# Taking row maxima off attention scores: from inside the contraction to a bf16 matmul of their own

## The chip, the cores and the metric
One core of a Trainium2 chip runs the whole program. The metric is the device time of one execution in microseconds; the figure for the kernel before is the median of three runs.

## The reference, cut to what matters
A two-layer decoder on `x` of shape (32, 128, 128). Layer 0 has a 16-head attention, a gated cross attention and a mixture of experts; layer 1 has the attention that is changed here, a cross projection and a second mixture. The attention of layer 1:

```python
NH, HD = 16, 8                      # 16 heads of 8; 4 "t" heads, 12 "s" heads
st = jnp.einsum('bthd,bshd->bths', Qt, Kt)
ss = jnp.einsum('bthd,bshd->bths', Qs, Ks)
score = jnp.concatenate([-sig * st, ss], axis=2) * SCALE
attn = jax.nn.softmax(score, axis=-1)
V = (x @ Wv).reshape(B, T, NH, HD)
ctx = jnp.einsum('bths,bshd->bthd', attn, V).reshape(B, T, D)
return ctx @ Wout + bout
```

Only the row maximum that softmax subtracts is dealt with differently. Any value per row gives the same softmax; the maximum keeps the exponentials in range.

## The kernel before, in words
The 32 sequences are worked in G = 8 groups of GB = 4, so a tile is 128 partitions by W = 4 x 128 = 512 columns, and a PSUM bank holds one such f32 tile. Everything is ordered by hand: each engine has its own instruction list, and semaphores tie them. For a group g the order is: the 16 heads of layer 0 of the next group interleaved with the experts of this one (`heads_and_experts`), the gated cross attention (`xattn`), the projections of layer 1 (`project2`), and then `attn1`, where the change is. The first projections of the next head (`first_head`) stand inside `attn1`, and the rest of layer 1 is spread into the next group's heads.

`attn1` handles 16 heads as SLOTS = 4 slots of QUADS = 4 heads. A quad r lives in partitions 32r to 32r+31, and slot n keeps, through `slot_mask`, the 8 rows of its head (`k2[n]`, written by ScalarE in `mask_k2`). TensorE runs, in this order:

- `scores2(n)`: scores in queries-by-keys form, 16 matmuls of K = 32 (four quads by four sequences), into four banks of a ring of six, `ring2`. VectorE reduces each bank to its row maxima (line 830, four reductions a slot).
- `turn_max(i)` for slots 2i and 2i+1: four transposes (line 1874) bring the maxima into bank 7. VectorE then runs `less_max(i)` (line 824): queries minus maxima, one 128x512 subtraction, written to `q2_less[i]`.
- `scores2_T(n)`: the scores again in keys-by-queries form, with `q2_less`, 16 matmuls into the ring. ScalarE takes the exponentials of the four banks (`p2`).
- `heads2(n)`: sums and weighted values, 8 recorded matmuls of 512 columns for the sums and 32 for the values.

The list is `scores2(0)`, (router of the next group), `scores2(1)`, `scores2(2)`, `turn_max(0)`, `scores2(3)`, `scores2_T(0)`, `turn_max(1)`, `scores2_T(1)`, `heads2(0)`, `scores2_T(2)`, `token_ranks`, `heads2(1)`, `scores2_T(3)`, (first head), `heads2(2)`, `heads2(3)`. The records hold two instructions for each f32 matmul, so 16 matmuls are 32 records.

How the maximum gets into the contraction: a head uses 8 of the 32 rows of its quad, so other rows are free. `mask_k2` writes `k2[n] = bank * slot_mask + max_row`, where `max_row` (columns 20 to 23 of `cols`) puts a 1 in one spare row per slot: 16, 17, 0, 1. The maxima are stored in `max2` in a 128-column layout (rest zero, cleared by GpSimd in `clear_max`), so that after the transpose each stands in the row that meets that 1:

```python
# VectorE, less_max(i)
v.tensor_tensor(q2_less[i], q2, bank[7][:], ALU.subtract).then_inc(mx2_sb, 1)
# VectorE, per slot
v.tensor_reduce(max2[n // 2][:, :, r, max_col[n]], rows(ring2[(4 * n + r) % 6]), X, ALU.max)
# ScalarE, mask_k2
fn(k2[n], bank[5][:], ACT.Identity, bias=max_row[:, n:n + 1], scale=slot_mask[:, n:n + 1])
```

A similar piece exists elsewhere, in `xattn`: `gates_parts` (lines 581 to 584) splits eight rows of f32 maxima into three bf16 parts in `m_parts` (rows 0, 32 and 64 on), and one bf16 matmul with `sel24` (-1 in the rows of a chosen maximum, 128 columns) writes minus that maximum into every row of a bank.

The last group, G-1, runs `attn1` after the first blocks of the second mixture, without router, ranks or first head.

Of the kernel before, what the change touches and what calls it, by code (L numbers as in the profile page):

```python
# [23 lines left out]
GB = 4  # L24
G = B // GB
W = GB * N
# [25 lines left out]
def decoder(nc, a, out, x5_scratch, x5T_scratch, x_sorted, y_sorted):  # L52
# [6 lines left out]
    with ExitStack() as ctx:  # L59
# [3 lines left out]
        def sem(name):  # L63
            return ctx.enter_context(nc.semaphore(name))
# [3 lines left out]
        def rows(ap, d=D):  # L68

            return ap[:, 0:GB * d].rearrange("p (b d) -> p b d", b=GB)  # L70
# [16 lines left out]
        sgn, top_rows, low_rows, ones_col = (cols[:, i:i + 1] for i in range(4))  # L87
        half_cols = cols[:, 40:72]
        head_mask1 = cols[:, 8:16]
        slot_mask, max_row = cols[:, 16:16 + SLOTS], cols[:, 16 + SLOTS:16 + 2 * SLOTS]  # L90
        rank = cols[:, 32:40]
        block_no = cols[0:1, 72:72 + BLOCKS]
        before, ones_sq = res["before"], res["ones_sq"]
# [71 lines left out]
        past, owner_f = sb("past", 1, BLOCKS, E0), sb("owner_f", 1, BLOCKS)  # L165
        owner = sb("owner", 1, BLOCKS, dtype=i32)
        v2 = work[:, 18 * W:22 * W].rearrange("p (b h w) -> p b h w", b=GB, h=H2)


        max2 = [wk[i].rearrange("p (b r c) -> p b r c", b=GB, r=QUADS) for i in (10, 12)]  # L170
        max_col = (2 * DH2, 2 * DH2 + 1, 0, 1)
        q2, k2, ctx2, rden2 = wk[0], [wk[1], wk[2], wk[3], wk[16]], hid[1], wk[17]
        q2_less = [wk[17], q2]
        with_bout, with_xb = hid[2], hid[3]
        prob2 = [wk[i] for i in (4, 5, 6, 7, 8, 9, 14, 15)]
        ring2 = [bank[i] for i in (3, 4, 0, 1, 5, 2)]
# [20 lines left out]
        fold, fold_sb, sums_inv, head_out = (sem(n) for n in ("fold", "fold_sb", "sums_inv", "head_out"))  # L197
        x_tr, x_T_sb, t_tr, t_T_sb = (sem(n) for n in ("x_tr", "x_T_sb", "t_tr", "t_T_sb"))
        attn_out, ctx_read, v2_clear = sem("attn_out"), sem("ctx_read"), sem("v2_clear")
        max2_clear = sem("max2_clear")  # L200
        half_down = sem("half_down")
        gates, gate_v, gate_a, gate_rows, gate_T, gate_aT, gate_eM = (sem(n) for n in (
            "gates", "gate_v", "gate_a", "gate_rows", "gate_T", "gate_aT", "gate_eM"))
# [158 lines left out]
        def _(dve):  # L362
# [67 lines left out]
            def decay_tables():  # L430

                sc = DH2 ** -0.5
                link(v.tensor_scalar(q_scale[:], p_sig[:, H0:H0 + 1], -sc, None, ALU.mult))
                link(v.tensor_tensor(q_scale[:], q_scale[:], top_rows, ALU.mult))
                link(v.scalar_tensor_tensor(q_scale[:], low_rows, sc, q_scale[:], ALU.mult, ALU.add))
                v.memset(v1[:], 1.0)
                v.memset(m_parts[:], 0.0)
                v.memset(tok[:], 0.0).then_inc(tables, 1)
                dve.wait_ge(par_a, 8)
                for h in range(H0):  # L440
                    last = v.scalar_tensor_tensor(wgt[:, h], dec[:, h], rnu[:, h:h + 1], wgt[:, h], ALU.mult, ALU.mult)
                link(last)
                mask_b = mask_ij[:].unsqueeze(1).broadcast_to([128, H0, N])
                link(v.scalar_tensor_tensor(bias_t[:], bias_t[:], -0.5 * DH0, mask_b, ALU.mult, ALU.add))
# [373 lines left out]

            def attn1(g, more, first_head):

                def less_max(i):

                    dve.wait_ge(mx2_T, g * 2 + i + 1)
                    v.tensor_tensor(q2_less[i], q2, bank[7][:], ALU.subtract).then_inc(mx2_sb, 1)

                dve.wait_ge(max2_clear, g + 1)
                for n in range(SLOTS):
                    dve.wait_ge(s2, g * SLOTS + n + 1)
                    for r in range(QUADS):
                        v.tensor_reduce(max2[n // 2][:, :, r, max_col[n]], rows(ring2[(4 * n + r) % 6]), X, ALU.max).then_inc(mx2, 1)  # L830
                    if n == 0 and more:
                        router_softmax(g, 1)
                    if n == 2:
                        less_max(0)
                less_max(1)
                if more:
                    router_choice(g, 1)
                v.tensor_scalar(cbc[:], csum[:].unsqueeze(2).broadcast_to([128, GB, N]), 1.0 / N, None,
                                ALU.mult).then_inc(ctx_mean, 1)
                if more:  # L840
                    dve.wait_ge(ctx_mean, g + 1)
                    context_sum()
                    sort_tokens(g, 1)
                if first_head:
                    attn0_slot(0, g, 2)
                dve.wait_ge(o2, g * SLOTS + SLOTS)
                dve.wait_ge(sums2_inv, g + 1)
                v.tensor_tensor(ctx2, bank[6][:], rden2, ALU.mult).then_inc(o2_T, 1)
# [184 lines left out]
        def _(act):  # L1033
# [12 lines left out]
            def fn(o, i, f, **k):  # L1046
                return nc.scalar.activation(o, i, f, **k)  # L1047
# [98 lines left out]
            def mask_k2(g):  # L1146

                act.wait_ge(qkv2, g * 3 + 1)
                for n in range(SLOTS):
                    fn(k2[n], bank[5][:], ACT.Identity, bias=max_row[:, n:n + 1],  # L1150
                       scale=slot_mask[:, n:n + 1]).then_inc(k2_masked, 1)

            def attn0_T(g, d):

# [214 lines left out]
        def _(pool):  # L1369
# [46 lines left out]
                q.indirect_dma_start(rows(y_back[i // GB])[:, i % GB], None, y_sorted,  # L1416
                                     bass.IndirectOffsetOnAxis(ap=slot_id[:, i:i + 1], axis=0)).then_inc(gathered, 16)

            def clear_max():

                q.memset(wk[10], 0.0)
                q.memset(wk[12], 0.0).then_inc(max2_clear, 1)

            def xattn(g, d):

                pool.wait_ge(in_ctx, tally(g, d, 32, 32))
# [13 lines left out]
                        gather(g, 2 * h - 7)  # L1440
                if d:
                    q.memset(work[:, 18 * W:22 * W], 0.0).then_inc(v2_clear, 1)
                    clear_max()
                pool.wait_ge(norm_x.out, tally(g, d, LNS, 3))
                q.tensor_tensor(moe_bias[:], tok[:],
                                res["b_sh"][:].unsqueeze(1).broadcast_to([128, GB, D]), ALU.add).then_inc(xb_done, 1)
# [63 lines left out]
            for i in range(TOPK * GB):  # L1510
                gather(G - 1, i)
            q.memset(work[:, 18 * W:22 * W], 0.0).then_inc(v2_clear, 1)
            pool.wait_ge(h_done, BLK + AHEAD)
            clear_max()
            attn1(G - 1)
            tail(G - 1, 0)

# [3 lines left out]
        def _(pe):  # L1521
            def mm(o, l, r, start=True, stop=True):
                return nc.tensor.matmul(o, l, r, start=start, stop=stop, skip_group_check=True)  # L1523
# [323 lines left out]
            def attn1(g, logits_read, more, first_head):  # L1847
# [18 lines left out]
                def turn_max(i):  # L1866

                    pe.wait_ge(mx2, g * H2 + 8 * i + 8)
                    if i == 0:
                        pe.wait_ge(rt_v, logits_read)  # L1870
                    if i == 1:
                        pe.wait_ge(mx2_sb, g * 2 + 1)
                    for b in range(GB):
                        last = nc.tensor.transpose(rows(bank[7])[:, b], max2[i][:, b].rearrange("p r c -> p (r c)"),
                                                   ident[:])
                    last.then_inc(mx2_T, 1)

                def scores2_T(n):

                    pe.wait_ge(mx2_sb, g * 2 + n // 2 + 1)  # L1880
                    pe.wait_ge(mx2, g * H2 + min(4 * n + 14, H2))
                    if n >= 1:
                        pe.wait_ge(p2, g * H2 + 4 * n - 2)
                    for b in range(GB):
                        for r in range(QUADS):
                            rr = slice(32 * r, 32 * r + 32)
                            last = mm(rows(ring2[(16 + 4 * n + r) % 6])[:, b], rows(k2[n][rr])[:, b],
                                      rows(q2_less[n // 2][rr])[:, b], start=b == 0)
                    last.then_inc(sT2, 1)

                def heads2(n):
# [212 lines left out]
def layouts(inp):  # L2104
# [31 lines left out]
    cols[:, 3], cols[:, 40:72], cols[:, 5], cols[:, 6], cols[:, 7] = 1, -0.5, 1e-5, 1, np.pi / 2  # L2136
    cols[:, 8:16] = (i[:, None] // DH1 == np.arange(H1)) * DH1 ** -0.5
    cols[:, 16:20] = i[:, None] % 32 // DH2 == np.arange(SLOTS)
    cols[:, 20:24] = i[:, None] % 32 == (2 * DH2, 2 * DH2 + 1, 0, 1)
    cols[:, 32:40] = 8 - np.arange(8)  # L2140
    cols[:, 72:] = np.arange(BLOCKS)
    e = np.arange(8)
# [63 lines left out]
```

## Time and profile before

| | |
|---|---|
| median of three runs | 2227.15 us (2220.43 to 2229.44) |
| the profiled execution | 2220.43 us, its span 2218.6 us |
| TensorE matmul busy | 83% of the span, 14,008 instructions |
| VectorE busy | 74%, 4,050 instructions |
| ScalarE busy | 51% |
| GpSimd busy | 38% |
| mean granted TensorE clock | 0.935 of full |

Busy shares are means over stages that have different limits. Times inside the profile count from the start of the span.

### The profile page before, as it was taken

To read this page: it belongs to the slowest core of one execution; us is meant where nothing else is said; L and a number is where in the kernel's file an instruction comes from. 1 tells how busy PE (TensorE), PEld (TensorE's weight loads), DVE (VectorE), ACT (ScalarE), POOL (GpSimd) and SP (SyncE) were. 2 spreads that over 40 slices of the span, in tenths; PEclk is the share of its full clock that TensorE was granted. 3 is DMA by queue.
4 is the path that set the end of the run, shared out by engine and by line. 5 is a ranking of instruction groups with operands and counts; after the bars stand their busy time and mean duration, and the time that the engine had idled before them with its cause. 6 is when DMAs were issued, how large, how long until landed. Compare 5 with 4: busy or idle time off the path is not lost.

```text
span 2218.6 us, 39588 instructions
## 1 busy us (share of the span) xinstructions
PE 1843.3 (83%) x14008; PEld 1342.8 (61%) x14008; DVE 1642.6 (74%) x4050; ACT 1122.1 (51%) x3181; POOL 851.3 (38%) x782
## 2 busy tenths in 40 slices
PE   3886588978897898888897898788898889777798
PEld 1565356855686567755685567655686567655464
DVE  7985896689947895689848994789657994735455
ACT  5562266435653556445653566446653565344443
POOL 1552464317513563327512662437422751412000
PEclk9998799979997999989997999889997999889899
DMA  4000010402040011302040012201040203323000
GB/s 152 1 1 10 13 64 6 137 11 77 1 128 14 27 60 32 110 11 77 1 133 19 22 56 80 62 23 65 6 134 14 73 4 104 113 88 120 11 15 24
DMA packets 72490, 116.55 MB, mean 53 GB/s; under 512 B 7822, under 2 KB 46870, under 8 KB 71782
## 3 DMA queue, kind: packets, MB, share of 16 engines
q1 hardware_dynamic: 66758, 100.90, 14.2%
q0 software_dynamic: 5536, 13.12, 2.0%
q8 instruction: 113, 1.85, 0.4%
q14 instruction: 83, 0.68, 0.1%
HBM read 94.66 MB, written 18.28 MB: 51 GB/s over the span
## 4 chain that ended last, share of the span: by engine, by line
DVE 40%; PE 34%; issue 13%; ACT 5%; POOL 5%; DMA 2%; SPq 1%; another core or an unknown queue 0%; DVEq 0%; POOLq 0%; ACTq 0%
PE bank L1523 32%; DVE work L519 13%; DVE bank L528 5%; DVE work L517 4%; DVE work L537 3%; ACT work L1047 3%; POOL hid L1416 2%; DVE work L830 2%; PE bank L1527 1%; DVE norm_t_st L449 1%; DVE norm_x_st L449 1%; POOL work L1396 1%; DVE acc L740 1%; DMA hid<-y_sorted,slot_id 1%; DVE negmax L539 1%
## 5 line engine op out<-in xcount | busy, mean ns | idle before, releaser
L1523 PEld LDWEIGHTS bank<-work 128*128 128x128 f32 (+2 forms) x5152 | 384.2, 198 | 171.6 <-issue 164.7
L1523 PE MATMUL bank<-work 128*128 128x128 f32 (+2 forms) x5152 | 415.5, 306 | 68.5 <-DVE work L830 29.7
L1047 ACT ACTIVATE work<-bank 128x512 f32<-128x512 f32 (+1 forms) x560 | 246.4, 519 | 230.9 <-PE bank L1523 200.1
L519 DVE TENSOR_TENSOR work<-bank,table_space 64x512 f32<-64x512 f32 x512 | 352.2, 688 | 6.8
L1384 POOL TENSOR_TENSOR work<-work 128x512 f32<-128x512 f32 x128 | 163.5, 1278 | 355.2 <-PE bank L1523 276.0
L1047 ACT ACTIVATE work<-work 128x512 f32<-128x512 f32 (+1 forms) x338 | 196.6, 618 | 119.3 <-DVE work L607 66.6
L1047 ACT ACTIVATE work<-work,negmax 128x128 f32<-128x128 f32 x512 | 199.1, 390 | 99.6 <-DVE negmax L539 99.6
L1391 POOL TENSOR_TENSOR work<-sb_ident,nrm 128x512 f32<-128x512 f32 x128 | 133.3, 1041 | 200.2 <-ACT nrm L1047 199.4
L1047 ACT ACTIVATE hid<-bank,w_ring 128x128 f32<-128x128 f32 x480 | 136.4, 370 | 128.4 <-PE bank L1523 128.3
L1523 PE MATMUL bank<-work,table_space 128*128 128x512 f32 x256 | 139.8, 628 | 66.5 <-DVE negmax L539 58.4
L517 DVE TENSOR_TENSOR work<-bank,table_space 128x512 f32<-128x512 f32 x256 | 173.6, 678 | 19.7 <-PE bank L1523 14.2
L528 DVE SCALAR_TENSOR_TENSOR bank<-table_space,nrm,bank 128x128 f32<-128x128 f32 x512 | 144.6, 350 | 38.3 <-PE bank L1523 34.6
L1523 PEld LDWEIGHTS bank<-vo,x_T 128*128 128x128 f32 x1024 | 131.5, 192 | 67.7 <-issue 42.1
L1396 POOL TENSOR_TENSOR work<-work 128x512 f32<-128x512 f32 x128 | 162.7, 1271 | 2.9 <-DVE work L519 2.9
L1523 PE MATMUL bank<-x_T,sb_wq 128*128 128x512 f32 x256 | 144.8, 648 | 15.1 <-DVE work L519 10.7
L1523 PE MATMUL bank<-vo,x_T 128*128 128x128 f32 x1024 | 136.3, 276 | 23.5 <-ACT work L1047 23.5
L1401 POOL TENSOR_TENSOR work<-work,rsum 128x512 f32<-128x512 f32 x128 | 132.9, 1041 | 53.6 <-DVE rsum L508 53.6
L1523 PE MATMUL bank<-work,w_ring 128*128 128x128 f32 x960 | 132.2, 282 | 7.2 <-DVE work L724 4.2
L1523 PE MATMUL bank<-x_T,sb_wk 128*128 128x512 f32 x256 | 133.1, 602 | 5.8 <-DVE work L519 5.8
L1047 ACT ACTIVATE bank<-bank 128x512 f32<-128x512 f32 x128 | 74.8, 584 | 122.7 <-DVE bank L531 122.7
L1523 PE MATMUL bank<-w_ring,hid 128*128 128x128 f32 x960 | 128.6, 279 | 7.8 <-ACT hid L1047 7.8
L1523 PEld LDWEIGHTS bank<-work,w_ring 128*128 128x128 f32 x960 | 118.2, 194 | 16.4 <-DVE work L724 7.9
(294 smaller groups left out, 3297.7 us busy)
## 6 DMA issues: line engine op xcount, KB each, us to landing
w_ring<-in_w_routed SPq DMA_DIRECT2D x120, 514.0 KB, 4.7
x_quad<-x_sorted SPq DMA_DIRECT2D x24, 256.0 KB, 2.9
y_sorted<-y_quad SPq DMA_DIRECT2D x24, 256.0 KB, 4.3
x_T<-in_x_T POOLq DMA_DIRECT2D x9, 256.0 KB, 3.0
x_row<-in_x_row POOLq DMA_DIRECT2D x9, 256.0 KB, 4.0
ctx_T<-in_ctx_T SPq DMA_DIRECT2D x8, 256.0 KB, 2.7
work<-in_ctx_row SPq DMA_DIRECT2D x8, 256.0 KB, 3.0
out<-act_row SPq DMA_DIRECT2D x8, 256.0 KB, 2.3
```

The costliest lines, as they stand in the source:

```text
L449: last = v.bn_stats(n.st[:, b, :], src[:, b])
L517: v.tensor_tensor(rows(wk[i]), rows(src), bc_h(cosT, s), ALU.mult)
L519: last = v.tensor_tensor(rows(wk[i + 1][o]), rows(src[p]), sinT[o, s].unsqueeze(1).broadcast_to([DH0, GB, N]), ALU.mult)
L528: last = v.scalar_tensor_tensor(M[:, b], dec_inv[:, h], nrm[:, h % 2, b:b + 1], M[:, b], ALU.mult, ALU.add)
L537: link(v.scalar_tensor_tensor(rows(wk[12]), rows(bank[4 + h % 2]), coef[:, h:h + 1], bc_h(bias_t, h), ALU.mult, ALU.add))
L830: v.tensor_reduce(max2[n // 2][:, :, r, max_col[n]], rows(ring2[(4 * n + r) % 6]), X, ALU.max).then_inc(mx2, 1)
L1047: return nc.scalar.activation(o, i, f, **k)
L1384: q.tensor_tensor(wk[4 + s % 2][:], wk[0][:], wk[1][:], ALU.add).then_inc(qk_rot, 1)
L1391: q.tensor_tensor(rows(wk[(22, 10)[h % 2]]), ident[:].unsqueeze(1).broadcast_to([128, GB, N]), nrm[:, h % 2, 4:8].unsqueeze(2).broadcast_t ...
L1396: q.tensor_tensor(wk[6 + s % 2][:], wk[2][:], wk[3][:], ALU.add).then_inc(qk_rot, 1)
L1401: q.tensor_tensor(P, P, rsum[:, h % 2, :].unsqueeze(2).broadcast_to([128, GB, N]), ALU.mult).then_inc(prob, 1)
L1523: return nc.tensor.matmul(o, l, r, start=start, stop=stop, skip_group_check=True)
```

## The change
The maxima no longer pass through the queries. `max2` becomes a small tile of 16 columns per sequence; each turn transposes 8 of them into rows 0 to 7 of bank 7. VectorE splits these 8x512 values in four linked steps into three bf16 parts (`split_max`, in place of `less_max`). `scores2_T(n)` opens each of its four banks with a bf16 matmul (K = 72, 128x512) that writes minus the maximum, and the K = 32 matmuls then add onto it with the plain `q2`. The ones in `k2` go, and so do the two GpSimd memsets of `clear_max` with the wait on them; in the last group GpSimd also no longer waits for `h_done` there. One memset of the new tile is added at the start.

```diff
-        max2 = [wk[i].rearrange("p (b r c) -> p b r c", b=GB, r=QUADS) for i in (10, 12)]
-        max_col = (2 * DH2, 2 * DH2 + 1, 0, 1)
+        max2 = sb("max2", 128, GB, SLOTS, QUADS)
+        m2_parts = [m_parts, sb("m2_parts", 72, W, dtype=bf16)]
...
+                v.memset(m2_parts[1][:], 0.0)
...
-                def less_max(i):
-
+                def split_max(i):
+
+                    P = m2_parts[i]
+                    rest_of = rden2[0:8, :]
                     dve.wait_ge(mx2_T, g * 2 + i + 1)
-                    v.tensor_tensor(q2_less[i], q2, bank[7][:], ALU.subtract).then_inc(mx2_sb, 1)
-
-                dve.wait_ge(max2_clear, g + 1)
+                    link(v.tensor_copy(P[0:8, :], bank[7][0:8, :]))
+                    link(v.tensor_tensor(rest_of, bank[7][0:8, :], P[0:8, :], ALU.subtract))
+                    link(v.tensor_copy(P[32:40, :], rest_of))
+                    v.tensor_tensor(P[64:72, :], rest_of, P[32:40, :], ALU.subtract).then_inc(mx2_sb, 1)
...
-                        v.tensor_reduce(max2[n // 2][:, :, r, max_col[n]], rows(ring2[(4 * n + r) % 6]), X, ALU.max).then_inc(mx2, 1)
+                        v.tensor_reduce(max2[:, :, n, r], rows(ring2[(4 * n + r) % 6]), X, ALU.max).then_inc(mx2, 1)
...
-                    fn(k2[n], bank[5][:], ACT.Identity, bias=max_row[:, n:n + 1],
-                       scale=slot_mask[:, n:n + 1]).then_inc(k2_masked, 1)
+                    fn(k2[n], bank[5][:], ACT.Copy, scale=slot_mask[:, n:n + 1]).then_inc(k2_masked, 1)
...
-            pool.wait_ge(h_done, BLK + AHEAD)
-            clear_max()
...
-                        last = nc.tensor.transpose(rows(bank[7])[:, b], max2[i][:, b].rearrange("p r c -> p (r c)"),
-                                                   ident[:])
+                        last = nc.tensor.transpose(rows(bank[7][0:8])[:, b],
+                                                   max2[:, b, 2 * i:2 * i + 2].rearrange("p n r -> p (n r)"), ident[:])
...
+                    for r in range(QUADS):
+                        mm(ring2[(16 + 4 * n + r) % 6][:], sel24[:, (n % 2) * 4 + r], m2_parts[n // 2][:], stop=False)
                     for b in range(GB):
                         for r in range(QUADS):
                             rr = slice(32 * r, 32 * r + 32)
-                            last = mm(rows(ring2[(16 + 4 * n + r) % 6])[:, b], rows(k2[n][rr])[:, b],
-                                      rows(q2_less[n // 2][rr])[:, b], start=b == 0)
+                            last = mm(rows(ring2[(16 + 4 * n + r) % 6])[:, b], rows(k2[n][rr])[:, b], rows(q2[rr])[:, b],
+                                      start=False)
```

## Rows read from the trace of the kernel before

**Rows 1.** The chain that ended last, within `attn1` of group 1: start us, us, what.
```profile
713.41 1.30 DVE work L830 x2
...
714.85 2.12 PE bank L1523 x32
...
716.99 1.09 ACT work L1047 x2
...
718.22 14.98 PE bank L1523 x270
```

**Rows 2.** Timeline of the same stretch: start us, us, instruction, idle time before it.
```profile
712.23 0.68 DVE L824 TENSOR_TENSOR work<-work,bank 128x512 f32<-128x512 f32 x1
713.41 2.48 DVE L830 TENSOR_REDUCE work<-bank 128x4 f32<-128x512 f32 x4 [0.51 <-PE bank L1523]
...
718.02 0.69 DVE L824 TENSOR_TENSOR work<-work,bank 128x512 f32<-128x512 f32 x1 [2.12 <-PE bank L1874]
...
720.24 1.29 PE L1523 MATMUL bank<-work,sb_ones 128*32 128x512 f32 x8
...
722.57 0.21 DVE L680 TENSOR_REDUCE picked_sum<-picked 128x8 f32<-128x32 f32 x1
...
723.44 0.41 PE L1523 MATMUL bank<-picked,sb_before 128*128 128x32 f32 x2
```

**Rows 3.** Windows of group 1's `attn1`: length, busy time by engine, granted clock.
```profile
714.00:718.00 4.00, 3.13 (x36) 2.54 (x36) 1.90 (x4) 1.01 (x3) 0.00 (x0) 0.50 0.02 4
...
722.00:727.00 5.00, 5.00 (x114) 3.86 (x110) 4.26 (x23) 2.50 (x5) 0.00 (x0) 1.00 0.22 81
```

**Rows 4.** Timeline of `xattn`, TensorE, at full clock.
```profile
673.98 0.38 PE L1523 MATMUL bank<-m_parts,sel 72*128 72x512 bf16 x1
674.20 1.05 PE L1523 MATMUL bank<-seq_T,x_quad 128*128 128x128 f32 x8
```

**Rows 5.** The same, TensorE, at half clock.
```profile
204.02 0.63 PE L1523 MATMUL bank<-m_parts,sel 72*128 72x512 bf16 x1
204.45 1.49 PE L1523 MATMUL bank<-seq_T,work 128*128 128x128 f32 x8
```

**Rows 6.** Timeline of `gates_parts`, VectorE: first and last of four.
```profile
1885.23 0.40 DVE L581 CAST m_parts<-work 8x512 bf16<-8x512 f32 x1
...
1886.83 0.68 DVE L584 TENSOR_TENSOR m_parts<-work,m_parts 8x512 bf16<-8x512 f32 x1
```

**Rows 7.** Groups of instructions by shape, whole span: busy us, mean ns | idle before.
```profile
L724 DVE COPY work<-bank 128x512 f32<-128x512 f32 x24 | 16.5, 688 | 20.6 <-PE bank L1669 19.3
...
L1523 PEld LDWEIGHTS bank<-m_parts,sel 72*128 72x128 bf16 x64 | 9.7, 151 | 0.0
...
L1421 POOL MEMSET work<- 128x512 f32 x8 | 4.3, 538 | 4.2 <-DVE w_ring L935 4.2
```

**Rows 8.** Timeline, TensorE: second transposed slot, groups 1 and 6.
```profile
718.22 2.09 PE L1523 MATMUL bank<-work 32*128 32x128 f32 x32 [0.24 <-ACT work L1047]
...
1945.89 1.27 PE L1523 MATMUL bank<-work 32*128 32x128 f32 x32 [0.24 <-ACT work L1047]
```

**Rows 9.** Timeline of the last group's `attn1`.
```profile
2065.16 0.67 DVE L824 TENSOR_TENSOR work<-work,bank 128x512 f32<-128x512 f32 x1
2065.76 2.48 DVE L830 TENSOR_REDUCE work<-bank 128x4 f32<-128x512 f32 x4
...
2067.19 1.17 PE L1523 MATMUL bank<-work 32*128 32x128 f32 x32 [1.81 <-DVE work L830]
```

**Rows 10.** Timeline of group 1 around `attn1`.
```profile
692.58 1.12 PE L1527 MATMUL bank<-sb_ident,act_row 128*128 128x128 f32 x4 [6.08 <-DVE act_row L459]
...
694.38 2.07 PE L1523 MATMUL bank<-seq_T,sb_wk 128*128 128x512 f32 x2 [0.69 <-ACT seq_T L1047]
...
700.93 1.27 POOL L1445 TENSOR_TENSOR moe_bias<-tok,sb_b_sh 128x512 f32<-128x512 f32 x1 [13.24 <-DVE tok L459]
...
728.58 1.02 PE L1523 MATMUL bank<-x_T,sb_wk 128*128 128x512 f32 x2
```

More of the change, by code:

```diff
@@ L89, in decoder @@
         head_mask1 = cols[:, 8:16]
-        slot_mask, max_row = cols[:, 16:16 + SLOTS], cols[:, 16 + SLOTS:16 + 2 * SLOTS]
+        slot_mask = cols[:, 16:16 + SLOTS]
         rank = cols[:, 32:40]
@@ L167, in decoder @@
         v2 = work[:, 18 * W:22 * W].rearrange("p (b h w) -> p b h w", b=GB, h=H2)
-        max2 = [wk[i].rearrange("p (b r c) -> p b r c", b=GB, r=QUADS) for i in (10, 12)]
-        max_col = (2 * DH2, 2 * DH2 + 1, 0, 1)
+        max2 = sb("max2", 128, GB, SLOTS, QUADS)
+        m2_parts = [m_parts, sb("m2_parts", 72, W, dtype=bf16)]
         q2, k2, ctx2, rden2 = wk[0], [wk[1], wk[2], wk[3], wk[16]], hid[1], wk[17]
-        q2_less = [wk[17], q2]
         with_bout, with_xb = hid[2], hid[3]
@@ L199, in decoder @@
         attn_out, ctx_read, v2_clear = sem("attn_out"), sem("ctx_read"), sem("v2_clear")
-        max2_clear = sem("max2_clear")
         half_down = sem("half_down")
@@ L833, in attn1 @@
                     if n == 2:
-                        less_max(0)
-                less_max(1)
+                        split_max(0)
+                split_max(1)
                 if more:
@@ L1417, in gather @@
                                      bass.IndirectOffsetOnAxis(ap=slot_id[:, i:i + 1], axis=0)).then_inc(gathered, 16)
-            def clear_max():
-                q.memset(wk[10], 0.0)
-                q.memset(wk[12], 0.0).then_inc(max2_clear, 1)
             def xattn(g, d):
@@ L1512, in _ @@
             q.memset(work[:, 18 * W:22 * W], 0.0).then_inc(v2_clear, 1)
-            pool.wait_ge(h_done, BLK + AHEAD)
-            clear_max()
             attn1(G - 1)
@@ L2138, in layouts @@
     cols[:, 16:20] = i[:, None] % 32 // DH2 == np.arange(SLOTS)
-    cols[:, 20:24] = i[:, None] % 32 == (2 * DH2, 2 * DH2 + 1, 0, 1)
     cols[:, 32:40] = 8 - np.arange(8)
```

## The prediction

> **What bounds the kernel now.** I began with the page's busy shares, TensorE 83% and VectorE 74% of the span: neither is full, so a microsecond counts only by the stage it falls in. The change lives in `attn1`, so the next view is the chain that ended last inside it, for group 1 as a pattern for groups 0 to 6. Here the reader is to see a hand-over VectorE, TensorE, ScalarE, and then TensorE alone for 14.98 us without a break [rows 1]. That unbroken piece holds `scores2_T(1)` to `heads2(3)`: whatever is added to TensorE there is added to the end. The timeline of the same stretch shows what VectorE does between [rows 2], and the windows show the clock: 0.50 of full, that is 1.2 GHz, around `scores2_T(0)`, and 2.4 GHz further on [rows 3]. Last I looked for each new operation elsewhere in the kernel; `xattn` has nearly all of them [rows 4 to 7].
>
> **Part 1: four linked VectorE steps for one subtraction, first turn.** The old subtraction runs from 712.23 to 712.91; the maxima of slot 3 begin at 713.41, held by TensorE, so there are 0.50 us of slack behind it [rows 2]. The new chain resembles `gates_parts`, which takes 1885.23 to 1887.51 = 2.28 us for its four [rows 6]. Its first step reads SBUF; the new one reads PSUM, where a copy took 0.69 against 0.40 us [rows 6, 7]. That bounds the split at 2.28 and 2.57 us; I take 2.57, as the source is PSUM. It is 1.89 longer than the 0.68 it replaces; less 0.50 of slack, the reductions of slot 3 start 1.39 later. `scores2_T(0)` waits for two of them (713.41 + 1.30, then 0.14 of issue, start 714.85 [rows 1]), so it starts 1.39 later too. Queued behind the split on VectorE are just these reductions, and TensorE has nothing else before them. Low end: 1.1. In the last group the reductions follow the subtraction without idle [rows 9], so there the whole 1.89 counts.
>
> **Part 2: the split of the second turn.** It follows the transposes behind `scores2_T(0)` and takes 2.57. `heads2(0)` waits for it, since bank 7 is reused. What hides it is `scores2_T(1)`: in the old trace `scores2_T(0)` ends at 716.97, `heads2(0)` starts at 720.24 [rows 1, 2], 3.27 later, and the new `scores2_T(1)` is longer by its own four matmuls. The split is done 1.05 + 2.57 = 3.6 after the same end. With at least 0.88 more in `scores2_T(1)` that is about 4.1 against 3.6. At full clock TensorE gets there 1.25 + 1.17 + 0.88 = 3.3 after, and the transposes take less too; so I cost it at nothing, and at 0.3 a group if the cover is too short. Late next is the router's choice on VectorE, wanted by `token_ranks`: it was ready at 722.78 for a start at 723.44 [rows 2], 0.66 of slack. VectorE comes later there by 1.39 + 1.72 + 1.89 = 5.0, TensorE by all additions before `token_ranks`, 1.39 + 1.72 + 1.04 + 0.88 = 5.0. The slack stays; nothing is added.
>
> **Part 3: sixteen bf16 matmuls a group.** In `xattn` the same shape at full clock occupies TensorE from 673.98 to 674.20, 0.22 us, though its record is 0.38 long; the rest is latency under the next matmul [rows 4]. At half clock it is 204.45 - 204.02 = 0.43 [rows 5]. Four stand at the head of each `scores2_T`:
> - slot 0 runs at half clock [rows 3]: 4 x 0.43 = 1.72. It is on the path [rows 1], since its exponentials release the next slot.
> - slot 1: before, this slot took from 1.27 to 2.09 us over the seven groups, 1.69 in the mean of the seven, because the clock rises somewhere inside it [rows 8]. At full clock a slot's 32 records take 1.17 [rows 9]. Being some 3 us later, slot 1 may run at full clock wholly: 1.17 + 0.88 - 1.69 = +0.36. If the rise moves along with it: +1.72. I take the middle, 1.04, because nothing in the trace says which.
> - slots 2 and 3 at full clock: 8 x 0.22 = 1.76, inside the unbroken piece [rows 1].
>
> A rule of the Trainium skill speaks for a higher price: "TensorE: Matmul & The Clock Gate", "The mechanism", has LDWEIGHTS overlapping matmuls in flight only when the row groups differ, and the new ones all share theirs. By that rule each pays its load; the rival on loads below says what that gives. The trace disagrees as far as it goes: the load of the next, 128-row matmul fits within the 0.22 us [rows 4].
>
> **Part 4: what goes away.** The transposes turn 8 columns instead of 128. Whatever that saves of the 1.05 us from the end of `scores2_T(0)` to the subtraction [rows 1, 2] is lost: after `scores2_T(0)`, slot 1 waits for two exponentials to 718.08 [rows 1], as before. The memsets took 0.54 us each on GpSimd [rows 7], and GpSimd idles 13.24 us afterwards until the tokens are ready [rows 10]: nothing. If VectorE was slowed by them while they ran, the gain would be at most 2 x 8 x 0.54 = 8.6 us; no row shows such a wait, so I take nothing, and leave this to the low side of the range. Masking `k2` without the bias may be a little shorter. The token norm that queues behind it on ScalarE waited no more than its own inputs, and `scores2(1)` waits for later work on ScalarE: nothing, bounds 0 and -1 us in all. The one new memset is at most a 0.54 us memset's price [rows 7]; I take 0.3.
>
> **Sum.** Groups 0 to 6: 1.39 + 1.72 + 1.04 + 1.76 = 5.91 each, 41.4. The last group at full clock [rows 9]: 1.89 + 16 x 0.22 = 5.4. With 0.3, 47.1 us. The profiled execution took 2220.4, the median of the runs 6.7 more. On the first the sum gives 2267.5, on the second 2274.3; I say 2271. Own range: low, 1.1 + 1.72 - 0.8 (if the clock rises inside slot 0) + 0.36 + 1.76 = 4.1 a group, 34 in all, 2254 on the profiled time; high, 1.39 + 1.72 + 1.72 + 1.76 = 6.6, 52 in all, 2279 on the median.
>
> **Rivals.**
> - *Loads not hidden.* If the four bf16 matmuls of a slot, each with new weights, can't have their loads under the one before, each adds 0.15 us [rows 7]: 128 x 0.15 = 19, giving 2290. For it: no row has two such matmuls in a row, and K = 32 loads follow them. Against: the next load is hidden in the one case there is [rows 4]. Chance 0.12.
> - *The clock comes back sooner.* More TensorE work where it stood at half. If it is full from `scores2(2)` on, each of slots 2, 3 and T(0) is 0.92 shorter (2.09 to 1.17), slack behind the subtraction vanishes: 1.89 + 0.88 - 0.92 - 1.84 + 0.36 + 1.76 = 2.1 a group, 20 in all, 2244. For it: the last group did run so [rows 9]. Against: the first added work comes after slots 2 and 3. Chance 0.10.
> - *Not slower.* The same mechanism taken as far as it goes: the clock stays full from the projections on. Place: `project2`, where a projection took 2.07 against 1.02 us [rows 10]; three of them and the transposes are some 3.3. Then 2.1 - 3.3 = -1.2 a group, and with the last group, 5.4 - 3.3, and the memset -6 in all, 2218. It decides only if both stretches at half clock go; either alone leaves the kernel slower. Against: the clock is down there after TensorE idled 6.08 us for VectorE [rows 10], ahead of any changed instruction. Chance 0.04.
> - *The change doesn't lengthen TensorE's piece*, because the exponentials on ScalarE bound it. They take 1.09 us for two, against over 4 us of TensorE a slot, and the piece has no break [rows 1]. Then only the first split and slot 0 count: 7 x (1.39 + 1.72) + 1.89 + 0.88 = 24.5, giving 2248. Chance 0.03.
>
> **How the numbers follow.** The forecast has 0.71. To hold 8 in 10 the range takes the own range, 2254 to 2279, and reaches to the rivals on either side: 2245 to 2292. A change within 0.5% (11 us), about what a measurement of this kernel can tell from none, is left only to the not-slower rival and a sliver of the clock's: 0.05. Faster: 0.02. Slower: 0.93.
>
> **What would show it.** Right: bf16 records x128 more of 72x512; four VectorE steps of 2.3 to 2.6 us twice a group; the gap from the second turn's subtraction to `scores2_T(0)` longer by 1.4; `attn1` longer by about 6 us in groups 0 to 6; TensorE unbroken after slot 1; other stages unchanged. Wrong: bf16 starts 0.37 or more apart (loads), a different length of half clock per group, a wait in front of `heads2(0)` or `token_ranks`, or stages outside `attn1` moving.

## The result and the profile after

The changed kernel takes 2295.64 us in the median (2284.45 to 2302.69). The ratio to the kernel before, which took 2224.68 in the median of the four executions that it is compared with, is 1.0314 (95% interval 1.0262 to 1.0366): some 70 us slower. The profiled execution took 2291.94 us, 71.5 more than that of before. The sign was forecast, and the place for 57.6 of these 71.5 us; the forecast 2271 and its range up to 2292 were too low. The sum of terms was 47.1 us.

The profile page of the changed kernel, first the span and the instruction totals, then the chain that ended last:

```profile
span 2290.1 us, 39869 instructions
...
PE 1903.2 (83%) x14136; PEld 1361.8 (59%) x14136; DVE 1672.3 (73%) x4099; ACT 1120.7 (49%) x3181; POOL 843.9 (37%) x766
...
DVE 38%; PE 36%; issue 12%; POOL 5%; ACT 5%; DMA 2%; SPq 1%; DVEq 0%; POOLq 0%; ACTq 0%
```

TensorE's records grow by 128, VectorE's by 49 (3 x 16 and the memset), GpSimd's fall by 16: the change does what it says.

To see where the time went, one cut per group is enough: from the first projection of `project2` to the first matmul behind `heads2(3)`. The kernel before (length, TensorE's busy time, granted clock, then DMA), groups 0 to 7:

```profile
450.91:491.24 40.33, 33.93 (x470) 0.79 0.05 15
694.38:736.25 41.87, 36.20 (x470) 0.73 0.04 14
939.46:980.21 40.75, 33.72 (x471) 0.79 0.05 14
...
1922.57:1962.05 39.48, 31.39 (x462) 0.79 0.15 51
2051.35:2080.82 29.47, 22.68 (x437) 0.93 0.01 2
sum 313.29, PE 260.01; mean PE 32.50
```

The changed kernel, the same cut:

```profile
453.11:501.16 48.05, 40.03 (x487) 0.75 0.04 12
705.98:754.03 48.05, 39.89 (x487) 0.75 0.05 13
961.85:1009.91 48.06, 39.95 (x487) 0.75 0.04 12
...
1978.95:2022.93 43.98, 36.32 (x478) 0.73 0.10 32
2110.08:2150.45 40.37, 31.93 (x452) 0.76 0.01 2
sum 370.85, PE 305.66; mean PE 38.21
```

Of the 71.5 us, 57.6 lie in this cut and 13.9 outside it. The time at half clock in a row is 2 x (1 - clock) x length: for group 2 it was 2 x 0.21 x 40.75 = 17 us and is 2 x 0.25 x 48.06 = 24 us. In the last group it was 4 and is 19. This is time spent at half clock, not time lost: a slot's scores take 2.09 us in it instead of 1.17.

Group 2 in the timeline of the changed kernel, which answers to [rows 2]:

```profile
976.42 2.48 DVE L831 TENSOR_REDUCE max<-bank 128x4 f32<-128x512 f32 x4 [1.10 <-PE bank L1515]
...
978.82 0.67 DVE L823 CAST m_parts<-bank 8x512 bf16<-8x512 f32 x1
979.53 0.68 DVE L824 TENSOR_TENSOR work<-bank,m_parts 8x512 f32<-8x512 f32 x1
980.24 0.42 DVE L825 CAST m_parts<-work 8x512 bf16<-8x512 f32 x1
980.69 0.68 DVE L826 TENSOR_TENSOR m_parts<-work,m_parts 8x512 bf16<-8x512 f32 x1
981.40 2.48 DVE L831 TENSOR_REDUCE max<-bank 128x4 f32<-128x512 f32 x4
...
982.84 1.87 PE L1515 MATMUL bank<-m_parts,sel 72*128 72x512 bf16 x4 [2.90 <-DVE max L831]
...
984.64 2.09 PE L1515 MATMUL bank<-work 32*128 32x128 f32 x32
...
988.03 1.86 PE L1515 MATMUL bank<-m_parts,sel 72*128 72x512 bf16 x4 [0.35 <-ACT work L1048]
...
989.82 2.09 PE L1515 MATMUL bank<-work 32*128 32x128 f32 x32
...
991.84 1.40 PE L1515 MATMUL bank<-work,sb_ones 128*32 128x512 f32 x8
...
994.05 1.04 PE L1515 MATMUL bank<-m_parts,sel 72*128 72x512 bf16 x4
...
995.02 1.17 PE L1515 MATMUL bank<-work 32*128 32x128 f32 x32
```

The kernel before, the same slots of the same group:

```profile
956.71 0.67 DVE L824 TENSOR_TENSOR work<-work,bank 128x512 f32<-128x512 f32 x1
957.89 2.48 DVE L830 TENSOR_REDUCE work<-bank 128x4 f32<-128x512 f32 x4 [0.51 <-PE bank L1523]
...
959.33 2.09 PE L1523 MATMUL bank<-work 32*128 32x128 f32 x32 [1.49 <-DVE work L830]
...
962.71 1.33 PE L1523 MATMUL bank<-work 32*128 32x128 f32 x32 [0.24 <-ACT work L1047]
...
963.97 1.06 PE L1523 MATMUL bank<-work,sb_ones 128*32 128x512 f32 x8
964.86 2.16 PE L1523 MATMUL bank<-work 128*32 128x128 f32 x64
```

The reader is to follow TensorE. Its wait ahead of slot 0 grew from 1.49 to 2.90 us. Slot 1 now runs wholly at half clock, 988.03 to 991.84, where before it took 962.71 to 963.97. The granted clock is at half around slot 0 in both kernels. Windows of before, then of the changed kernel:

```profile
959.00:964.00 5.00, 4.43 (x72) 3.75 (x72) 2.73 (x9) 2.06 (x4) 0.00 (x0) 0.59 0.00 0
```

```profile
986.00:991.00 5.00, 4.65 (x44) 2.40 (x42) 3.05 (x8) 2.06 (x4) 0.00 (x0) 0.50 0.00 0
991.00:996.00 5.00, 5.00 (x96) 3.00 (x88) 4.38 (x23) 2.06 (x4) 0.00 (x0) 0.84 0.01 3
996.00:1001.00 5.00, 5.00 (x90) 3.40 (x86) 2.87 (x17) 2.06 (x4) 0.00 (x0) 1.00 0.30 107
```

The stretch at half clock itself, of before and then of the changed kernel:

```profile
949.40:963.10 13.70, 10.04 (x139) 8.31 (x135) 9.13 (x15) 1.85 (x5) 0.45 (x1) 0.50 0.00 1
```

```profile
972.10:992.60 20.50, 15.23 (x164) 9.41 (x160) 14.28 (x32) 2.92 (x7) 0.00 (x1) 0.50 0.00 1
```

The clock is full on either side of both. So the stretch grew from 13.7 to 20.5 us. It was 13.7 us in six of groups 0 to 6 before, and 20.5 in six of them in the changed kernel. A mean of 0.59 over five microseconds is 4.1 us at half, so before the clock was back near 963.1, 3.8 us after slot 0's start at 959.33. By the same working it is back near 992.6 in the changed kernel, 9.8 us after slot 0's first added matmul.

### The profile page after: what moved, and what is told of

It is laid out like the page before. It is cut to its first block, busy times and chain, and to the rows that moved or that the text cites. A ratio compares the mean times of both kernels' runs of the same rounds, so it can differ in the third digit from the quotient of the medians.

```text
span 2290.1 us, 39869 instructions
## 1 busy us (share of the span) xinstructions
PE 1903.2 (83%) x14136; PEld 1361.8 (59%) x14136; DVE 1672.3 (73%) x4099; ACT 1120.7 (49%) x3181; POOL 843.9 (37%) x766
## 3 DMA queue, kind: packets, MB, share of 16 engines
q8 instruction: 114, 1.87, 0.3%
## 4 chain that ended last, share of the span: by engine, by line
DVE 38%; PE 36%; issue 12%; POOL 5%; ACT 5%; DMA 2%; SPq 1%; DVEq 0%; POOLq 0%; ACTq 0%
PE bank L1515 33%; DVE work L516 12%; DVE bank L525 5%; DVE work L514 4%; ACT work L1048 3%; DVE work L534 3%; POOL hid L1416 2%; DVE max L831 2%; PE bank L1519 1%; DVE norm_t_st L446 1%; POOL work L1396 1%; DVE norm_x_st L446 1%; DMA hid<-y_sorted,slot_id 1%; DVE acc L737 1%; POOL work L1391 1%
## 5 line engine op out<-in xcount | busy, mean ns | idle before, releaser
L1515 PE MATMUL bank<-work 128*128 128x128 f32 (+2 forms) x5152 | 420.6, 308 | 53.1 <-DMA work<-in_wo 25.2
```

## The experiments

Thirteen variants, and both kernels once more. "Cut" is the sum of the eight windows above; it was 313.3 before.

| run | ratio to before (95%) | cut, us | outside, us | clock in the cut, groups 0 to 6 |
|---|---|---|---|---|
| before (first profile) | | 313.3 | 1905.3 | 0.73 to 0.79 |
| before_again | 1.0001 (0.9987 to 1.0014) | 318.1 | 1904.6 | 0.73 to 0.79 |
| changed (first profile) | 1.0314 (1.0262 to 1.0366) | 370.9 | 1919.3 | 0.73 to 0.83 |
| changed_again | 1.0279 (1.0249 to 1.0309) | 371.9 | 1914.4 | 0.72 to 0.79 |
| delay_only | 1.0134 (1.0108 to 1.0161) | 345.8 | 1908.6 | 0.68 to 0.80 |
| matmuls_only | 1.0232 (1.0204 to 1.0260) | 369.6 | 1915.8 | 0.69 to 0.80 |
| matmuls_late | 1.0115 (1.0078 to 1.0151) | 327.9 | 1915.8 | 0.74 to 0.85 |
| matmuls_early | 1.0201 (1.0163 to 1.0239) | 345.6 | 1919.7 | 0.67 to 0.79 |
| one_part_split | 1.0214 (1.0186 to 1.0242) | 357.8 | 1915.6 | 0.72 to 0.81 |
| changed_filled | 1.0282 (1.0254 to 1.0311) | 364.1 | 1926.2 | 0.78 to 0.89 |
| cast_on_scalar | 1.0197 (1.0175 to 1.0219) | 357.0 | 1916.4 | 0.70 to 0.81 |
| cast_on_scalar_filled | 1.0089 (1.0063 to 1.0115) | 332.2 | 1925.4 | 0.76 to 0.88 |
| before_filled | 0.9957 (0.9937 to 0.9978) | 301.1 | 1918.4 | 0.84 to 0.88 |
| before_filled_more | 0.9954 (0.9935 to 0.9973) | 306.9 | 1912.3 | 0.86 to 0.88 |
| before_filled_wide | 0.9982 (0.9969 to 0.9994) | 299.4 | 1923.9 | 0.84 to 0.88 |
| shift_5 | 1.0200 (1.0170 to 1.0229) | 316.6 | see below | 0.71 to 0.79 |
| shift_11 | 1.0402 (1.0372 to 1.0433) | 314.5 | see below | 0.78 to 0.79 |

**The two halves of the change.** *delay_only* is the kernel before with VectorE's new steps alone:

```diff
                     dve.wait_ge(mx2_T, g * 2 + i + 1)
+                    link(v.tensor_copy(m_parts[0:8, :], bank[7][0:8, :]))
+                    link(v.tensor_tensor(wk[11][0:8, :], bank[7][0:8, :], m_parts[0:8, :], ALU.subtract))
+                    link(v.tensor_copy(m_parts[32:40, :], wk[11][0:8, :]))
                     v.tensor_tensor(q2_less[i], q2, bank[7][:], ALU.subtract).then_inc(mx2_sb, 1)
```

> The kernel before, with three more linked VectorE steps of 8x512 (cast, subtract, cast, into scratch) ahead of each of the two subtractions of maxima; no added matmul. Theory A (clock not touched, costs as forecast): the first turn delays scores2_T(0) by about 1.4 us in groups 0 to 6 and 1.9 in the last, the second turn by up to 0.5 through heads2(0), in all 12 to 16 us slower; half clock inside attn1 stays at 13.7 us a group. Theory B (the longer idle of TensorE behind the split is what keeps the clock at half): the half-clock stretch grows by 3.4 us or more in each group, TensorE loses half of that again, 25 to 35 us slower, and the last group shows a half-clock stretch that it had not.

Measured: 1.34% or 30 us slower, double what theory A allows, and the last group at clock 0.75. But the clock is not all of it, and a longer wait alone did not always bring more half clock. Of groups 0 to 6, four kept 0.80 and still lost 2.6 to 3.3 us, not 1.4. Their timeline says why (group 5):

```profile
1718.89 2.09 PE L1526 MATMUL bank<-work 32*128 32x128 f32 x32 [2.77 <-DVE work L833]
...
1722.27 1.17 PE L1526 MATMUL bank<-work 32*128 32x128 f32 x32 [0.24 <-ACT work L1050]
...
1724.77 1.07 PE L1526 MATMUL bank<-work,sb_ones 128*32 128x512 f32 x8 [1.33 <-DVE work L827]
...
1728.85 0.38 PE L1526 MATMUL bank<-picked,sb_before 128*128 128x32 f32 x2 [1.04 <-DVE picked_sum L680]
```

Here the second split is not covered: `heads2(0)` waits 1.33 us for it and `token_ranks` 1.04 for the router behind it, since slot 1 is short without its four matmuls and at full clock. In the changed kernel slot 1 takes 3.8 us and neither wait shows. The late things named in the forecast's second part are real, and the cover named there is what hides them.

*matmuls_only* is the kernel before with the sixteen matmuls a group alone:

```diff
+                    for r in range(QUADS):
+                        mm(ring2[(16 + 4 * n + r) % 6][:], sel24[:, (n % 2) * 4 + r],
+                           sel24[:, 0:4].rearrange("p h n -> p (h n)"))
                     for b in range(GB):
                         for r in range(QUADS):
```

> The kernel before, with four bf16 matmuls (K = 72, 512 columns, constant data) ahead of each scores2_T, into the same banks, overwritten by the scores that follow; VectorE as before. Theory A: 8 x 0.22 + 1.72 + about 1 us a group, 35 us in all. Theory B (idle time is the cause): no idle is added, so the half-clock stretch stays at 13.7 us, slot 1 runs at full clock in most groups, and the cost is near 28 us (0.22 x 16 x 8) plus some 5. Theory C (the matmuls cost more than their 0.22 us, loads exposed): four of them take over 1.2 us at full clock and the whole is 50 us or more.

Measured: 2.32% or 52 us. Neither A's 35 nor B's 33, but not for C's reason. Four matmuls in a row cost 0.97 us at full clock, not over 1.2. What differs is the clock after slot 0, with the wait in front the same. Group 2 of this run, and its group 3:

```profile
980.30 1.87 PE L1523 MATMUL bank<-sel 72*128 72x512 bf16 x4 [1.49 <-DVE work L830]
...
985.48 1.86 PE L1523 MATMUL bank<-sel 72*128 72x512 bf16 x4 [0.25 <-ACT work L1047]
...
987.28 2.09 PE L1523 MATMUL bank<-work 32*128 32x128 f32 x32
...
1232.25 1.86 PE L1523 MATMUL bank<-sel 72*128 72x512 bf16 x4 [1.50 <-DVE work L830]
...
1237.43 1.02 PE L1523 MATMUL bank<-sel 72*128 72x512 bf16 x4 [0.28 <-ACT work L1047]
1238.38 1.17 PE L1523 MATMUL bank<-work 32*128 32x128 f32 x32
```

Group 3 had slot 1 at full clock and its cut was 44.37 us, 3.8 over before: that is the forecast's sum without the split and with slot 1 at its low bound, 1.72 + 0.36 + 1.76. Group 2, same instructions and same wait, had slot 1 at half and took 47.36; its stretch at half clock was 20.5 us, that of group 3 13.7. Six of the seven groups were of the second kind. So theory B, that added idle is needed, falls: the added work alone was enough to keep the clock at half through slot 1. What decides between the two kinds, with instructions and wait alike, no run shows.

The two halves don't add up either. Alone they lengthened the cut by 32.5 and 56.4 us, together by 57.6: once the matmuls are there, the split adds 1.2 us to the cut in these profiles (2.3 by changed_again), not the 11.6 of the forecast's sum.

**Which matmuls.** The same edit on slots 2 and 3 (`range(QUADS if n >= 2 else 0)`), then on slots 0 and 1 alone (`n < 2`):

> As matmuls_only, but the four added matmuls stand ahead of slots 2 and 3 alone, where TensorE runs without a break at full clock. If each costs its 0.22 us there and nothing else moves: 8 x 8 x 0.22 = 14 us, half-clock stretches of attn1 as before (13.7 us, slot 1 mostly at full clock). If the added matmuls cost by themselves what the pair costs in the changed kernel, 25 us or more.

> The same ahead of slots 0 and 1 alone. If the half-clock stretch is what the forecast missed: this half costs more than its twin, 25 to 38 us, with 20.5 us stretches in most groups. If the clock plays no part: 4 x 0.43 + 4 x 0.22 = 2.6 a group, 20 us.

Late: the cut grew by 14.6 us against 14 forecast. That the sums meet is in part luck: 4.0 of it is the last group, whose clock was 0.80 instead of 0.93. But four of groups 0 to 6 grew by 1.8 to 2.0 us, against 1.76 for eight matmuls. The whole time grew by 1.15% or 26 us; the rest is outside the cut, below. Early: the cut grew by 32.3 us against the 20 of an untouched clock, with the last group down to clock 0.72 and four of seven groups 4.2 to 6.3 us longer, three 0.5 to 2.1. The whole time grew by 2.01% or 45 us, over the 25 to 38 that were expected, and a stretch of 20.5 us at half clock or more stood in three groups, not in most. The price of a matmul at full clock was sized right; what the pair of early slots does to the clock was not.

**The split made short.** In *one_part_split* the changed kernel casts the maxima once and leaves the two remainders out:

```diff
-                    link(v.tensor_copy(P[0:8, :], bank[7][0:8, :]))
...
+                    v.tensor_copy(P[0:8, :], bank[7][0:8, :]).then_inc(mx2_sb, 1)
```

> The changed kernel, but the maxima are split into one bf16 part with one cast; the two remainders are left out, so a rounded maximum is subtracted (the same for the whole row, and the softmax doesn't depend on it). The sixteen matmuls stay. Theory A: 12 us faster than the changed kernel, so some 58 us slower than before. Theory B: TensorE idles no longer than before, the half-clock stretch falls back to 13.7 us, and the cost is that of the matmuls, 30 to 38 us. Theory C: 55 us or more.

Measured 2.14% or 48 us, against 2.79 and 3.14% in the two measurements of the changed kernel. The cut fell by 13.1 us, close to theory A's 12. Within it the groups differ: four of seven fell back to clock 0.81 and 44.4 to 44.5 us, 3.5 to 3.7 less each, two stayed within 0.8 of the changed kernel, and group 6 grew by 4.1. B's size of 30 to 38 is missed, and that a shorter wait brings the clock back isn't shown: it was back in a part of the groups, with the wait at 1.5 us in groups of either kind. Nor do the two prices of nearly the same steps agree, 1.2 us beside matmuls_only and 13.1 here; how much of either is scatter of the clock between executions, no run says. In *cast_on_scalar* ScalarE, idle there, makes that one cast, and VectorE nothing:

```diff
+                def cast_max(i):
+
+                    act.wait_ge(mx2_T, g * 2 + i + 1)
+                    fn(m2_parts[i][0:8, :], bank[7][0:8, :], ACT.Copy).then_inc(mx2_sb, 1)
```

> The changed kernel, with the maxima cast once, to one bf16 part, by ScalarE, which idles over 10 us there; VectorE has no work between the reductions. The two remainders are left out, which the softmax doesn't see (the same for a whole row). Idle theory: T(0) starts as early as before, the half-clock stretch is 13.7 us in those groups where TensorE's work falls as before; the matmuls' 3.9 us a group stay: 30 to 45 us slower than before, less than one_part_split or equal to it. If VectorE's single cast mattered still, it is 5 us or more better than one_part_split, above all in the last group.

1.97% or 44 us, within what was expected. Three of seven groups had long stretches at half clock, 20.5 to 23.9 us, though TensorE waited no longer than before (1.49 us ahead of slot 0 in groups 2 and 4, the first with a stretch of 13.7 us, the second of 23.9). The cut is 357.0 against 357.8: one cast on VectorE is within the slack that [rows 2] show, except in the last group, which was 3.9 us shorter with its clock at 0.86 instead of 0.74.

**TensorE's waits filled.** `fill(k)` issues k bf16 matmuls of 512 columns on constant data into bank 6, unused there:

```diff
+                def fill(k):
+
+                    for i in range(k):
+                        mm(bank[6][:], sel24[:, i % H1], sel24[:, 0:4].rearrange("p h n -> p (h n)"))
...
                 scores2(1)
+                fill(3)
                 scores2(2)
                 turn_max(0)
+                fill(1)
                 scores2(3)
+                fill(6)
                 scores2_T(0)
```

> The changed kernel, with bf16 matmuls into an unused bank where TensorE idles: three ahead of scores2(2), one ahead of scores2(3), six ahead of scores2_T(0), never longer than the wait they stand in. Theory A: no change against the changed kernel, or a few us slower. Theory B (the clock falls because TensorE idles): the second half-clock stretch of attn1 shrinks or is gone, slots at 1.17 us instead of 2.09, and it is 25 to 45 us faster than the changed kernel.

The cut got 7 us shorter, the clock in it rose a little (0.78 to 0.89), and the whole gained nothing that can be told: 1.0282 against 1.0279 and 1.0314 for the changed kernel. Groups 2 to 4 still took 48.05 us each. Theory B's 25 to 45 us are missed, though this was not a full trial of it: in group 2 a wait of 1.61 us was left ahead of slot 0, behind the six filling matmuls. On the kernel before, with three, one and three:

> The kernel before, with matmuls into an unused bank in TensorE's idle time: three ahead of scores2(2), one ahead of scores2(3), three ahead of scores2_T(0). If idle time brings the half clock: the second stretch in attn1 gets shorter than 13.7 us by 3 to 7, and 0 to 15 us are gained. If not: same as before, within 5 us.

> The same with two ahead of scores2(1), then six, three and seven, which fills the waits as they are at full clock and overruns them by 1 us each at half. If idle time brings the half clock, it stays at full in attn1 from scores2(0) on and some 15 to 25 us are gained (four slots shorter by 0.9 each in seven groups, less what the last group gives nothing). If not: 10 to 20 us slower.

Both are faster than the kernel before, by 0.43% and 0.46%, intervals clear of 1, and so faster than both kernels of this study. The profiled execution of before_filled doesn't show the gain: its cut is 12.2 us shorter, but it took 13 more outside. Group 2 of before_filled:

```profile
957.99 2.01 PE L1523 MATMUL bank<-work 32*128 32x128 f32 x32
959.93 0.82 PE L1523 MATMUL bank<-sel 72*128 72x512 bf16 x3
961.50 1.17 PE L1523 MATMUL bank<-work 32*128 32x128 f32 x32 [0.75 <-DVE work L830]
```

Slot 0 takes 1.17 us instead of 2.09. before_filled_more was expected to gain 15 to 25 us and gained about 10: at half clock its matmuls overrun the waits, as in group 2, where six took 2.74 us in a wait that was 1.48 before (cut 306.9 against 301.1). Three, one and one filling matmuls together with the one cast on ScalarE, and with slot 0's first two matmuls let go early (`pe.wait_ge(mx2, g * H2 + 12)` ahead of them, 14 behind):

> The same, with the first two of slot 0's bf16 matmuls let go before the reductions of slot 3 (their banks are free), and with filling matmuls in TensorE's waits, three, one and one. If idle and clock are the rest of the cost: half clock in attn1 under 12 us a group and 8 to 20 us slower than before, that is the plain 0.22 us of each added matmul. If not: 35 us or more.

0.89% or 20 us over before: the cut 332.2, 18.9 over before. But the filling gains in the unchanged kernel too, so the fair comparison is with before_filled: 31.1 us in the cut, and 29.5 by the two ratios. That is about the plain price of the added matmuls, 8 x 16 x 0.22 = 28 us, with most of the added wait and of the added half clock taken out. A try to fill also the wait ahead of the projections, with twelve more at the end of `xattn`:

> before_filled with twelve more such matmuls at the end of xattn, where TensorE waits some 6 us for VectorE ahead of the projections. If that idle time brings the first half-clock stretch: it shortens or goes, projections at 1.0 instead of 2.1 us, 5 to 20 us faster than before_filled. If the wait is longer than what they fill, the stretch stays and the time is that of before_filled within 5 us.

No gain against before_filled (0.9982 against 0.9957). The first stretch at half clock stayed.

**Outside the cut.** 13.9 us of the difference lie there. They sit in stages that no line of the change touches. Between groups 0 and 1 the two kernels run VectorE's steps at the same distances within 0.02 us for the first 126 us; then, between the heads and the experts, 1.66 us are lost at once. The windows of 3.5 us at that place, before and changed:

```profile
616.90:620.40 3.50, 3.50 (x24) 2.78 (x25) 1.10 (x4) 2.85 (x11) 1.69 (x2) 1.00 0.00 0
```

```profile
626.80:630.30 3.50, 3.50 (x20) 3.50 (x21) 1.14 (x4) 2.43 (x10) 1.65 (x2) 0.58 0.00 0
```

TensorE had waited 2.84 us in both, and got full clock in the one and half in the other. To see whether this belongs to the added work or to when the stages fall, *shift_5* and *shift_11* add seven and fifteen VectorE steps behind `heads2(3)`, where everyone waits:

```diff
                dve.wait_ge(sums2_inv, g + 1)
+                for _ in range(7):
+                    link(v.tensor_tensor(m_parts[0:8, :], res["w_up"][0:8, :], res["w_up"][0:8, :], ALU.subtract))
```

> The kernel before, unchanged, for a second profile. If the 12 us that the changed kernel lost outside attn1 are spread between executions: this profile's stages outside attn1 take 5 to 12 us more than in the first profile, with attn1 the same within 2 us. If they belong to the change: they take what they took in the first.

> The kernel before, with seven more linked VectorE steps of 8x512 at the very end of attn1, behind heads2(3), where all engines wait for VectorE: some 5 us a group are added and nothing else. If the time that other kernels lost outside attn1 comes from where their stages fall in time (the clock): the stages outside attn1, in which nothing is changed, take 5 to 15 us more in sum than in the two profiles of before, with more half clock. If it came from the added matmuls or steps: they take what they took, within 3 us.

> The same with fifteen steps, 10.8 us a group, which gives a group the length that it has in the changed kernel. By the first reading the stages outside lose 10 to 15 us as in the changed kernel; by the second nothing.

> The changed kernel once more, for a second profile. Half-clock stretches of 20 us in attn1 in most groups, as in the first; the stages outside attn1 12 us over before's if that belongs to the kernel, within 5 us of before's if it was this one execution.

before_again took 1904.6 outside, as the first profile; changed_again 1914.4, 10 more: so a loss of 9 to 15 us outside goes with the changed kernel and not with one execution. More half clock is not by itself the answer: by its mean clock, 0.925 against 0.935, before_again had some 44 us more of it than the first profile, some 24 of them outside the cut, and lost nothing there. Fifteen steps take 1016.83 - 1005.67 = 11.2 us, seven 5.2; less eight times that, the shifted kernels took 1910 and 1912 outside, 5 to 7 over before. That lies between both readings, and their added wait lowers the clock itself: in shift_11 TensorE waited 8.39 us for it in group 2, and its next eight matmuls took 2.07 us instead of 1.05. Every variant with more matmuls in `attn1`, the filled ones too, lost 7 to 21 us outside, delay_only 3. What the time was lost to is shown for one place (half clock where it had been full); why there remains open.

## Why the prediction was wrong, by its steps

- **The first split** (1.39 us later): the delay is right, its price in the whole is not settled (1.2 or 13.1 us in the cut, above). From the start of VectorE's work on the turned maxima to the next reduction it was 957.89 - 956.71 = 1.18 us and is 2.58, 1.40 more. The split took 2.55 against 2.57 forecast, its first step 0.67 from PSUM against 0.40 from SBUF [rows 6].
- **The second split hidden**: right in the changed kernel, and shown to hang on slot 1's length by delay_only. The 0.66 us of slack ahead of `token_ranks` was group 1's alone, whose clock was the lowest of the seven: in groups 2, 3 and 6 TensorE already waited there, 0.40, 0.25 and 0.47 us.
- **Slot 0** (1.72): 1.80 for its four at half clock, right.
- **Slots 2 and 3** (1.76): 0.97 for each four, 1.94, a little more than 0.22 a matmul; the rival of exposed loads (0.15 more each) is out. Here a sentence of the Trainium skill and the trace part: "TensorE: Matmul & The Clock Gate", "The mechanism", says that LDWEIGHTS overlaps with matmuls in flight only when the row group differs, while the four here share theirs and follow one another within 0.24 us, loads included. The same section also lets a load into the background weight buffer go ahead, and that fits the trace.
- **Slot 1** (1.04, bounds 0.36 and 1.72): inside groups 0 to 6 this is the term that failed. It took 3.81 us against 1.26 in group 2, 2.55 more, and `heads2(0)` behind it 2.21 against 1.87, again for the clock. I let the rise of the clock at most follow slot 1's own delay; it came 9.8 us after slot 0's start instead of 3.8, so the whole slot went at half, and the bound was set from a mean of 1.69 where before had already been partly slow. Over groups 0 to 6 the cut grew by 46.7 us against 41.4 in the sum: smaller than this term alone suggests, because `token_ranks` no longer waits (0.40 in group 2), the scores ahead came 0.27 earlier, group 1 had slot 1 at half clock already, and group 4 gained some clock elsewhere. Group 6 grew by only 4.5 because `heads2(3)` took 4.6 us there before, with four pauses of 0.28 to 0.44 us between its matmuls, and 1.9 in the changed kernel.
- **The last group** (5.4, at full clock): 10.9. The wait ahead of slot 0 went from 1.81 to 3.81 us, as forecast (1.89); with it the clock fell to half, which it had not in the profile that I read:

```profile
2123.52 1.17 PE L1515 MATMUL bank<-work 32*128 32x128 f32 x32 [0.96 <-DVE max L831]
2128.50 1.86 PE L1515 MATMUL bank<-m_parts,sel 72*128 72x512 bf16 x4 [3.81 <-DVE max L831]
2130.30 2.09 PE L1515 MATMUL bank<-work 32*128 32x128 f32 x32
```

  Slots 0 and 1 cost 2.7 us more each instead of 0.88. The clock there varies in the unchanged kernel too: before_again had 0.80 in that window and took 32.55 us instead of 29.47. Between the second profiles the last group grew by 5.3 us, the forecast's 5.4. So half of the 10.9 hangs on which execution was profiled.
- **Stages outside `attn1` unchanged**: wrong, 9 to 15 us, and the largest of the misses. The forecast named it as what would show it wrong, but put it at nothing without a reason and gave it no share of the range. Why these stages take longer stays open.
- **The rivals.** "The clock comes back sooner" did not occur: in the changed kernel the stretch at half clock grew. What shortened it was work in TensorE's waits ahead of slot 0, in before_filled. "Not slower" and "ScalarE bounds" did not occur.

So three steps failed. Against the 47.1 us of the sum, the first pair of profiles has 5.3 us more in groups 0 to 6 (the clock through slot 1), 5.5 more in the last group (the same, and the luck of the execution) and 13.9 outside the cut, where the sum had only the new memset's 0.3. The pieces, 46.7 + 10.9 + 13.9 = 71.5 us, are measured from that pair and are no test of this account. The second pair, changed_again and before_again, has 48.5 + 5.3 + 9.8 = 63.6 us.

## What to carry to other kernels

A cost on an engine whose clock is down near the edit isn't the instruction's time alone: ask what the edit does to when the clock comes back, and give the next few stages wholly at half clock as the upper bound. And look at more than one stage and more than one execution before you call a clock typical: group 1, read here as a pattern, and the last group of the first profile were both exceptions. Replacing a full-width operation by several narrow ones on a few partitions saves nothing here: the 8x512 subtraction took 0.68 us, the 128x512 one 0.67 to 0.69, and four linked steps took 2.55. And where an engine waits often and shortly in front of work that sets the end, filling these waits with harmless work can pay a little, 0.4% here on the kernel before and nothing that can be told on the changed one; what overruns the wait is lost again.

## What the runs showed of the hardware that was not expected

- With identical instructions and an identical wait of 1.5 us, TensorE had slot 1 at half clock in one group and at full in the next (matmuls_only, 47.36 and 44.37 us).
- In `attn1` the clock fell to half and stood there while TensorE waited only 0.45 to 1.5 us at a time between groups of matmuls, and matmuls into an unused bank lifted the granted clock of the cut from 0.79 to 0.86 in group 2 and made the kernel 0.43% faster. The Trainium skill, "TensorE: Matmul & The Clock Gate", in "A second HAM failure mode: psum-queue depth-cycling", describes short idle times between groups of matmuls that make the clock swing; the trace of before_filled agrees, with slot 0 of group 2 at 1.17 instead of 2.09 us once the waits were filled.
- A longer wait of TensorE did not always bring more half clock: in delay_only it waited 2.77 instead of 1.49 us ahead of slot 0, and in four of seven groups the stretch stayed at 13.7 us.
